# The attention mask copied into the scores' PSUM banks ahead of the matmul, with three score banks and two for maxima

## The diff under test

Each score tile from the fourth on gets its mask by a copy of `mask_k` into its PSUM bank, made before the matmul, which then adds to what stands there (`start=False`). The copies of heads 0, 1 and 2 are ScalarE's, that for the tile two further on right behind each exponential; head 3's are VectorE's. The first three tiles keep the identity matmul. The masking of probabilities is gone, with the waits for it. Score banks are three in place of two, banks for maxima two in place of three.

```diff
-MAX_BANKS = 3
+MAX_BANKS = 2
-MASKED_LATER = [SOME_LATER, MANY_LATER] + [MOST_LATER] * 4 + [MANY_LATER, LAST_LATER]
+SCORE_BANKS = 3
+SEED_AHEAD = 2
+VECTOR_SEEDS = (3,)
...
-    steps += [("side", 0)] + [("mask", j) for j in later[s] if j < 2]
+    steps += [("side", 0)] + [("seed", j) for j in VECTOR_SEEDS]
...
-    steps += [("mask", j) for j in later[s] if j >= 2]
...
+        def tile_number(b, g, s, j):
+            return (b * G + g) * SCORES + s * HG + j
+        def seeds_to(tile, by_vector):
+            return sum((t % HG in VECTOR_SEEDS) == by_vector for t in range(SCORE_BANKS, tile + 1))
...
 # GpSimd, add_tiles
-                    if read:
-                        pool.wait_ge(later_masked, later_count(u, read[-1], j))
...
 # ScalarE, exponential
-                act.activation(probs[:, s % 2, j, :], score_bank[j % 2][:, :], ACT.Exp,
+                tile = tile_number(b, g, s, j)
+                act.activation(probs[:, s % 2, j, :], score_bank[tile % SCORE_BANKS][:, :], ACT.Exp,
                                scale=SCALE).then_inc(exp_done, 1)
+                seed(tile + SEED_AHEAD)
+
+            def seed(tile):
+                if not SCORE_BANKS <= tile < B * G * SCORES or tile % HG in VECTOR_SEEDS:
+                    return
+                u, s, j = tile // SCORES, tile // HG % T, tile % HG
+                if u % G == 0 and j == 0:
+                    act.wait_ge(mask_k_ready, u // G * T + s + 1)
+                wait(act, exp_done, tile + 1 - SCORE_BANKS)
+                act.copy(score_bank[tile % SCORE_BANKS][:, :], mask_k[:, s, :]).then_inc(seeded, 1)
...
 # VectorE
-            def mask_later(b, g, s, j):
-                dve.wait_ge(exp_done, (b * G + g) * SCORES + (s * HG + j + 1))
-                dve.scalar_tensor_tensor(probs[:, s % 2, j, :], mask_k[:, s, :], -MASKED_EXP * MASKED,
-                                         probs[:, s % 2, j, :], ALU.add, ALU.min).then_inc(later_masked, 1)
+            def seed(b, g, s, j):
+                tile = tile_number(b, g, s, j)
+                if g == 0:
+                    dve.wait_ge(mask_k_ready, b * T + s + 1)
+                dve.wait_ge(exp_done, tile + 1 - SCORE_BANKS)
+                dve.tensor_copy(score_bank[tile % SCORE_BANKS][:, :], mask_k[:, s, :]).then_inc(vector_seeded, 1)
...
 # TensorE, score
-                wait(pe, exp_done, u * SCORES + (s * HG + j - 1))
-                to = score_bank[j % 2]
-                if j not in MASKED_LATER[u][s]:
+                tile = tile_number(b, g, s, j)
+                to = score_bank[tile % SCORE_BANKS]
+                if tile < SCORE_BANKS:
...
                     pe.matmul(to[:, :], identb[:, :], mask_k[:, s, :], start=True, stop=False)
+                else:
+                    by_vector = j in VECTOR_SEEDS
+                    pe.wait_ge(vector_seeded if by_vector else seeded, seeds_to(tile, by_vector))
                 pe.matmul(to[:, :], k_stack[0:3 * DH + 2, slot, j, s * P:(s + 1) * P],
-                          q_stack[0:3 * DH + 2, slot, j, :], start=(j in MASKED_LATER[u][s]), stop=True).then_inc(score_full, 1)
+                          q_stack[0:3 * DH + 2, slot, j, :], start=False,
+                          stop=True, skip_group_check=(tile >= SCORE_BANKS)).then_inc(score_full, 1)
...
 # TensorE, values
-                wait(pe, later_masked, later_count(u, s))
```

More of the change, by code:

```diff
@@ L73 @@
 MAX_FIRST = [0, 5, 12, 16]
-MAX_BANKS = 3
+MAX_BANKS = 2
 PARTS = 3
 PROLOGUE_MAXIMA = {12: range(6), 13: range(6, 12), 14: range(12, 16)}
-SOME_LATER, MANY_LATER, MOST_LATER = ([(2, 3), (3,), (3,), (2, 3)], [(1, 2, 3), (3,), (2, 3), (1, 2, 3)],
-                                      [(1, 2, 3)] * 4)
-LAST_LATER = [(0, 1, 2, 3), (0, 1, 2), (0, 1, 2), (0, 1, 2)]
-MASKED_LATER = [SOME_LATER, MANY_LATER] + [MOST_LATER] * 4 + [MANY_LATER, LAST_LATER]
+SCORE_BANKS = 3
+SEED_AHEAD = 2
+VECTOR_SEEDS = (3,)
 CHECK_AT = 2
@@ L130, in batch_work, with steps_of @@
     return items
-def steps_of(items, s, later):
+def steps_of(items, s):
     light = [it for it in items if it[1] == "m"]
@@ L271, in build_kernel @@
         max_bank = [bank(f"max{n}") for n in range(MAX_BANKS)]
-        score_bank = [bank("score0"), bank("score1")]
+        score_bank = [bank(f"score{n}") for n in range(SCORE_BANKS)]
         value_bank = bank("value")
@@ L293, in build_kernel @@
         score_full, exp_done, value_done = map(sem, ["score_full", "exp_done", "value_done"])
-        add_done, vector_add_done, later_masked = map(sem, ["add_done", "vector_add_done", "later_masked"])
+        add_done, vector_add_done = map(sem, ["add_done", "vector_add_done"])
+        seeded, vector_seeded = map(sem, ["seeded", "vector_seeded"])
         sum_copied, log_done, recip_ready = map(sem, ["sum_copied", "log_done", "recip_ready"])
@@ L308, in wait_alone @@
             eng.sem_inc(passed, 1)
-        def later_count(u, s, j=HG):
-            whole = sum(len(heads) for group in MASKED_LATER[:u] for heads in group)
-            return whole + sum(map(len, MASKED_LATER[u][:s])) + sum(head <= j for head in MASKED_LATER[u][s])
+        def tile_number(b, g, s, j):
+            return (b * G + g) * SCORES + s * HG + j
+        def seeds_to(tile, by_vector):
+            return sum((t % HG in VECTOR_SEEDS) == by_vector for t in range(SCORE_BANKS, tile + 1))
         def batches():
@@ L321, in stack_slot, with max_bank_of @@
             return (phase + g) % STACK_SLOTS
-        def max_bank_of(phase, g, n):
-            return max_bank[(phase + g + n) % MAX_BANKS]
+        def max_bank_of(u, n):
+            return max_bank[(u * MAXIMA + n) % MAX_BANKS]
         def tile_and_head(u, n):
@@ L351, in build_kernel @@
         last_work_bank = bank_number(B - 1, len(of_batch[B - 1]))
-        last_banks = max_bank[1:] + [last_work_bank, bank_number(B - 1, len(of_batch[B - 1]) + 1)]
+        last_score_bank = score_bank[(B * G * SCORES - 3) % SCORE_BANKS]
+        last_banks = [max_bank[1], last_score_bank, last_work_bank, bank_number(B - 1, len(of_batch[B - 1]) + 1)]
         def residual(b):
@@ L515, in add_tiles @@
                     pool.wait_ge(exp_done, u * SCORES + (s * HG + j + 1))
-                    read = [tile for tile in ((0, 1) if s == 1 else (s,)) if j in MASKED_LATER[u][tile]]
-                    if read:
-                        pool.wait_ge(later_masked, later_count(u, read[-1], j))
                     if s == 1:
@@ L617, in evacuate @@
                     if stacked is not None:
-                        wait(act, later_masked, later_count(stacked, nth))
+                        act.wait_ge(vector_seeded, seeds_to(tile_number(0, stacked, nth, HG - 1), True))
                     act.activation(mask_k[:, nth, :], bank_[:, 0:S // 2].bitcast(BF16), ACT.Copy,
@@ L701, in _ @@
                         items = slot_items(b, g, s)
-                        for step, what in steps_of(items, s, MASKED_LATER[b * G + g]):
+                        for step, what in steps_of(items, s):
                             if step == "score":
@@ L779, in maximum @@
                 t, j = tile_and_head(u, n)
-                scores = max_bank_of(phase, g, n)
+                scores = max_bank_of(u, n)
                 dve.tensor_tensor_reduce(scores[:, :], scores[:, :], mask_q[:, t, :],
@@ L822, in add_last_tiles @@
                     dve.wait_ge(add_done, u * ADDS + ((s - 2) * HG + j + 1))
-                    wait(dve, later_masked, later_count(u, s))
                     dve.tensor_tensor(prob_sum[:, j, :], prob_sum[:, j, :], probs[:, s % 2, j, :],
                                       ALU.add).then_inc(vector_add_done, 1)
-            def mask_later(b, g, s, j):
-                dve.wait_ge(exp_done, (b * G + g) * SCORES + (s * HG + j + 1))
-                dve.scalar_tensor_tensor(probs[:, s % 2, j, :], mask_k[:, s, :], -MASKED_EXP * MASKED,
-                                         probs[:, s % 2, j, :], ALU.add, ALU.min).then_inc(later_masked, 1)
+            def seed(b, g, s, j):
[4 more added lines that the diff above has]
+                dve.tensor_copy(score_bank[tile % SCORE_BANKS][:, :], mask_k[:, s, :]).then_inc(vector_seeded, 1)
             def weights_lo(name):
@@ L910, in _ @@
                                 maximum(u + 1, batch_next, phase, g + 1, what)
-                            if step == "mask":
-                                mask_later(b, g, s, what)
                             if (step, g, s) == ("sums", 1, 0) and not last:
                                 layernorm_apply(b + 1)
+                            if step == "seed":
+                                seed(b, g, s, what)
                             if step == "side":
@@ L996, in maximum @@
                 t, j = tile_and_head(u, n)
-                pe.matmul(max_bank_of(phase, g, n)[:, :], q_stack[0:3 * DH, slot, j, t * P:(t + 1) * P],
+                pe.matmul(max_bank_of(u, n)[:, :], q_stack[0:3 * DH, slot, j, t * P:(t + 1) * P],
```

(20 more changed lines are left out.)

## What the kernel has to compute

```python
h = relu(layernorm(x))                       # x: (16, 512, 512) float32
q, k, v = heads(h @ Wq + bq), heads(h @ Wk + bk), heads(h @ Wv + bv)   # 16 heads of 32
scores = einsum('bhqd,bhkd->bhqk', q, k) * 32 ** -0.5
scores = where(adj[:, None] == 0, -inf, scores)                        # adj: (16, 512, 512) int32
attn = softmax(scores, axis=-1)
out = x + einsum('bhqk,bhkd->bhqd', attn, v) @ Wo + bo
```

## The kernel as it stood

| | before |
|---|---|
| time, median of 3 | 289.11 us |
| span of the profiled execution, slowest core | 288.4 us |
| spans of the 8 cores | 283.9 to 288.4 us |
| TensorE, matmuls | 243.1 us, 84% |
| VectorE | 243.1 us, 84% |
| ScalarE | 129.1 us, 45% |
| GpSimd | 169.6 us, 59% |
| chain that ended last | PE 46%, DVE 30%, issue 10%, SyncE's queue 6% |

### One profiled run, no edit

How to read it: one execution, slowest core, us unless ns; L and a number is a source line. 1 busy time by engine, 2 the same in 40 slices (tenths; PEclk the granted TensorE clock), 3 DMA queues, 4 the chain that set the end, 5 groups by cost and what they waited for, 6 DMA issues and landing times.

```text
span 288.4 us, 3831 instructions; the slowest of 8 cores (283.9 to 288.4 us)
## 1 busy us (share of the span) xinstructions
PE 243.1 (84%) x1183; PEld 143.3 (50%) x1183; DVE 243.1 (84%) x444; ACT 129.1 (45%) x228; POOL 169.6 (59%) x118
## 2 busy tenths in 40 slices
PE   7379399989899869856999999989968499968995
PEld 7258277763455345414465655644534156512564
DVE  2561859378998998999999999999999978998843
ACT  1444341245455715561475376334643033548630
POOL 5454560037836991597639964995388636993300
PEclk9999779999999997998799999997999779968999
DMA  7969997005401740260008000844071000100003
GB/s 153 282 89 326 231 231 183 5 0 123 99 2 38 184 148 2 63 155 2 3 9 207 7 0 23 195 143 154 0 174 46 36 3 36 41 36 0 2 0 145
DMA packets 16676, 25.81 MB, mean 89 GB/s; under 512 B 3984, under 2 KB 4240, under 8 KB 16656
## 3 DMA queue, kind: packets, MB, share of 16 engines
q1 hardware_dynamic: 16592, 25.56, 34.9%
q10 hardware_dynamic: 64, 0.02, 0.0%
HBM read 10.75 MB, written 2.10 MB: 45 GB/s over the span
## 4 chain that ended last, share of the span: by engine, by line
PE 46%; DVE 30%; issue 10%; SPq 6%; DMA 3%; ACT 2%; DVEq 0%; ACTq 0%
PE work L943 15%; DVE probs L830 11%; DVE max L781 9%; PE value L1045 8%; PE max L997 7%; PE score L1021 6%; DMA res<-in_adj_dram 3%; SPq L414 3%; PE work L1054 2%; DVE top L781 2%; PE score L1020 2%; DVE mask_q L771 2%; SPq L378 2%; PE max L1039 1%; ACT probs L657 1%
## 5 line engine op out<-in xcount | busy, mean ns | idle before, releaser
L657 ACT ACTIVATE probs<-score 128x512 f32<-128x512 f32 x128 | 73.1, 598 | 66.6 <-PE score L1021 61.1
L781 DVE CUSTOM_DVE_ANT_0 max<-max,mask_q 128x512 f32<-128x512 f32 x128 | 86.1, 707 | 15.0 <-PE max L997 11.8
L830 DVE SCALAR_TENSOR_TENSOR probs<-mask_k,probs 128x512 f32<-128x512 bf16 x85 | 87.2, 1059 | 2.2 <-ACT probs L657 2.2
L530 POOL TENSOR_TENSOR prob_sum<-prob_sum,probs 128x512 f32<-128x512 f32 x49 | 75.4, 1565 | 5.7 <-DVE probs L830 3.1
L523 POOL TENSOR_TENSOR prob_sum<-probs 128x512 f32<-128x512 f32 x28 | 38.0, 1367 | 62.2 <-ACT probs L657 24.0
L997 PE MATMUL max<-stacks 96*128 96x512 f32 x128 | 54.5, 442 | 12.3 <-DVE top L781 12.0
L1021 PE MATMUL score<-stacks 98*128 98x512 f32 x128 | 60.8, 498 | 2.0 <-ACT probs L657 1.8
L1045 PE MATMUL value<-probs,v_sb 128*32 128x512 f32 x256 | 38.5, 676 | 7.4 <-DVE probs L830 7.4
L997 PEld LDWEIGHTS max<-stacks 96*128 96x128 f32 x128 | 25.0, 198 | 35.0 <-DVE top L781 30.8
L1021 PEld LDWEIGHTS score<-stacks 98*128 98x128 f32 x128 | 25.5, 202 | 14.0 <-ACT probs L657 6.4
L1020 PE MATMUL score<-mask_k,identb 128*128 128x512 bf16 x43 | 17.2, 401 | 1.9 <-DMA stacks<-top_lo 1.1
(11 more groups left out here) (143 smaller groups left out, 399.3 us busy)
## 6 DMA issues: line engine op xcount, KB each, us to landing
stacks<-parts SPq DMA_DIRECT2D x84, 128.0 KB, 2.3
x_sb<-in_x_dram SPq DMA_DIRECT2D x12, 256.0 KB, 5.0
stacks<-attn_hi SPq DMA_DIRECT2D x12, 128.0 KB, 3.6
probs<-in_L_gnn_Wq_dram SPq DMA_DIRECT2D x2, 512.0 KB, 8.3
probs<-in_L_gnn_Wk_dram SPq DMA_DIRECT2D x1, 1024.0 KB, 11.8
prob_sum<-in_L_gnn_Wv_dram SPq DMA_DIRECT2D x1, 1024.0 KB, 12.4
res<-in_adj_dram SPq DMA_DIRECT2D x4, 256.0 KB, 9.9
probs<-in_L_gnn_Wo_dram SPq DMA_DIRECT2D x1, 1024.0 KB, 13.4
```

Source lines behind the costliest of these rows:

```text
L530: pool.tensor_tensor(prob_sum[:, j, :], prob_sum[:, j, :], probs[:, s % 2, j, :], ALU.add).then_inc(add_done, 1)
L657: act.activation(probs[:, s % 2, j, :], score_bank[j % 2][:, :], ACT.Exp, scale=SCALE).then_inc(exp_done, 1)
L781: dve.tensor_tensor_reduce(scores[:, :], scores[:, :], mask_q[:, t, :], 1.0, NEG_MAX, ALU.add, ALU.max, top[:, j * T + t:j * T + t + 1]).t ...
L830: dve.scalar_tensor_tensor(probs[:, s % 2, j, :], mask_k[:, s, :], -MASKED_EXP * MASKED, probs[:, s % 2, j, :], ALU.add, ALU.min).then_inc ...
```

## Measured

New time over old: 1.054, so slower.

The changed kernel takes 304.8 us (median of 4, 303.12 to 310.24) against 288.81 us of the kernel before on the same chip: ratio 1.054, 95% interval 1.0486 to 1.0594. It is 16 us slower; 265 us was forecast.

A forecast was written before the change was run, and what follows sets the result against it. VectorE was taken as the bound from 70 us, TensorE as the next. The 20 us gained from 100 to 220 us, scaled to 28 us for 70 to 240 us, less 4, gave 289 less 24: 265 us, between 254 and 279.

The forecast's parts named there:

- VectorE sets the pace, and the change takes 44 us of 118 us off it in four groups of heads: From 100 to 220 us: 55.3 us of VectorE masking goes, 11 us of copies come; work falls from 118 to about 74 us.
- VectorE stops being the bound, so TensorE's work is the next one: From 100 to 220 us: TensorE, busy 105.0 us, loses 4 to 6 us and bounds at about 100; at most 20 us gained.
- 4 us off for waits and two maxima banks: From 70 to 240 us: some 4 us off the 28 us gain, for fewer maxima banks, copy waits and close busy sums.
- The sentence on the slower side: Score products wait for ScalarE's queued copies, maxima for two banks; 1 us stalls in 32 slots, about 292 us; slower: 0.07.
- Two maxima banks cost little: Two maxima banks in place of three were only one part of the some 4 us taken off the gain.

## Review

### Why the prediction was wrong

**The main cause.** The change was to make the kernel 24 us faster and made it 16 us slower, 304.8 against 288.8 us. The mask copy of head 3 stands in VectorE's in-order queue behind that slot's side work, and TensorE, in order too, waits for it ahead of the score. On core 0 these waits of matmuls come to 15.9 us, and 14.6 of them lie in the first batch. Its three longest are 3.96 us behind the next batch's layernorm statistics, 3.24 us behind a late layernorm part and a correction of the reciprocals, and 4.70 us behind such a correction and the conversion of the next mask. With that copy alone moved up behind the slot's second score, the kernel took 291.3 us (287.8 to 293.8); with all copies on ScalarE, 289.0 us, ratio 0.9997 (0.9954 to 1.004). Both give back all or most of the loss; the first keeps the two maxima banks and ScalarE's copies as the change had them.

**The waits come with a lower clock.** Around them TensorE's granted clock is down: 0.66 from 75 to 85 us on core 0 and 0.50 from 140 to 150 us, and the eight value products take 1.94 us in place of 1.06 us. A reader sees the two levels, 2.4 and 1.2 GHz, in the durations. The Trainium skill, "TensorE: Matmul & The Clock Gate", section "HAM oscillation — how this bites in real kernels", describes a kernel whose waits return TensorE to the half clock again and again; the trace agrees with that, as the mean clock of 70 to 160 us is 0.75 on core 0 with the waits and 0.94 with the copy moved up. But the long waits alone don't account for it. The clock fell within the first of them (1.00 from 74 to 76 us, 0.50 from 77 us), yet it stood at 0.50 from 101 and from 136 us on, well before the second (up to 113.67 us) and the third (up to 145.29 us) began, next to waits of 0.7 to 1.3 us. How the 20.4 us lost in the first batch divide between waits and slow work wasn't measured separately.

**Step by step.**

- *VectorE sets the pace, and the change takes 44 us of 118 us off it in four groups of heads.* The work did go, 243.1 to 180.0 us over the span, and the copies cost what was assumed (712 and 601 ns against 0.7 and 0.6 us). The waits for masked probabilities, 15.9 us of GpSimd and 7.4 us of the value products, went with it. The sizes were right.
- *VectorE stops being the bound, so TensorE's work is the next one.* This step failed. It added up busy times, and took an engine with spare time to be an engine that holds nobody up. The copy turned VectorE into a supplier ahead of every fourth score; before, its masking came after the exponential and only the value products, a slot later, and the sums waited for it. VectorE was 60% busy in the changed kernel and still held TensorE up.
- *4 us off for waits and two maxima banks.* Far too small: the waits for VectorE's copy alone are 15.9 us. The sentence on the slower side named TensorE stalling by a microsecond in each of 32 slots, mainly behind ScalarE; the stalls were few and long, and behind VectorE. ScalarE's part is minor: with its copies made one tile earlier the kernel still took 302.8 us.
- *Two maxima banks cost little.* In the kernel before, where VectorE is full, taking the third bank away costs 17 us (306.6 us), so this was mis-sized too, and the bank is the strongest rival. But giving it back to the changed kernel at the price of a score bank left 303.1 us, and with the copy moved up as well 292.6 us. And with two maxima banks and the copy moved up the kernel took 291.3 us. The bank is not what made the changed kernel slow.

**Where the expected gain went.** Even with the copy out of VectorE's way the kernel only draws level. On core 0, with the copy moved up, VectorE is busy for 125.3 of the 180 us from 70 to 250 us in place of 173.4, and TensorE for 158.1 in place of 156.2: its idle time, 21.9 us, hardly shrank from 23.8. Its weight loads wait 38.0 us for VectorE's maxima (29.2 before) through two banks, and 18.5 us for ScalarE's copies, which the kernel before didn't have. With three maxima banks and two for scores as well (waits of that kernel's slowest core) the first falls to 18.7 us, and the waits for ScalarE's and VectorE's copies rise to 24.3 and 9.5 us, from 18.5 and 4.1. So new waits of an in-order TensorE stand where the gain was expected. That they took all of it is a reading of the traces, and no run shows it. What an arrangement with a bank more on both sides, or the moved copy together with ScalarE's copies made one tile earlier, would give stays open; neither was tried.

### What to carry to other kernels

When work moves from behind an operation to ahead of it, find its place in the supplying engine's order of work and read what stands in front of it there; a lower busy sum says nothing about that. Put such a copy near the first point where its bank is free, ahead of work that nobody waits for, and not before that point: with the copy moved up, VectorE itself waited 16.0 us at it for exponentials. And before a bank is taken from one pair of engines, ask how long its consumer stays away with other work; where VectorE had masking to do between the maxima, the third bank was worth 17 us.

### What the runs showed of the hardware

GpSimd became faster though nothing of it was changed. Its additions into the sum, in the kernel before and then in the changed one:

```profile
L530 POOL TENSOR_TENSOR prob_sum<-prob_sum,probs 128x512 f32<-128x512 f32 x49 | 75.4, 1565 | 5.7 <-DVE probs L830 3.1
```

```profile
L526 POOL TENSOR_TENSOR prob_sum<-prob_sum,probs 128x512 f32<-128x512 f32 x49 | 63.6, 1316 | 14.7 <-ACT probs L654 14.6
```

That is 249 ns less for each of 49 (12 us in all), with VectorE's masking of probabilities gone, which itself took 1,059 ns in the mean over the span and 1,185 ns from 100 to 220 us, while half of the 85 took 686 ns or less. The Trainium skill, "SBUF — State Buffer", section "Who interferes with whom", says that a VectorE instruction with two inputs in SBUF contends with a GpSimd instruction that reads SBUF; the masking had two such inputs, and the trace agrees. The time didn't follow: in the kernel before, ScalarE's waits for GpSimd's sums came to 4.6 us in all, and TensorE had none.
